# Another global order of steps in an attention and convolution kernel on eight cores

**Profiler page.** The page is one execution under the profiler, slowest core; times in us unless marked ns, Lnnn a source line. Parts: engine busy times, 40 slices in busy tenths (PEclk is TensorE's granted clock), DMA queues, the critical chain, the costliest instruction groups (busy, mean ns, idle before and its releaser), DMA issues.

```text
span 338.2 us, 6457 instructions; the slowest of 8 cores (336.7 to 338.2 us)
## 1 busy us (share of the span) xinstructions
PE 332.2 (98%) x2248; PEld 150.5 (44%) x2248; DVE 282.3 (83%) x526; ACT 234.5 (69%) x346; POOL 141.2 (42%) x146
## 2 busy tenths in 40 slices
PE   8999999999999999999999999989999999999996
PEld 3434433222222323223333543355556568656784
DVE  3688878888887778887789999979999998999974
ACT  3565664656566588978899989968898784755342
POOL 4646620003200023564646695986721042386410
PEclk9888888888888888888899999999999999999999
DMA  5358260010033007203400512332027002300011
GB/s 127 86 116 134 49 123 1 16 36 3 2 18 29 34 32 123 38 1 17 45 20 9 132 26 16 81 80 17 3 65 175 12 2 50 92 2 2 32 34 62
DMA packets 18960, 16.43 MB, mean 49 GB/s; under 512 B 8640, under 2 KB 15088, under 8 KB 18928
## 3 DMA queue, kind: packets, MB, share of 16 engines
q1 hardware_dynamic: 18504, 16.02, 25.4%
q10 hardware_dynamic: 424, 0.00, 0.1%
HBM read 1.76 MB, written 1.05 MB: 8 GB/s over the span
## 4 chain that ended last, share of the span: by engine, by line
PE 85%; SPq 7%; ACT 3%; DVE 2%; issue 2%; DMA 1%; POOL 0%; ACTq 0%; POOLq 0%; DVEq 0%
PE o_ps L1271 16%; PE st L1253 15%; PE mxs L1230 12%; SPq L867 6%; PE misc L1112 5%; PE misc L1230 4%; PE st L1112 3%; PE misc L1080 2%; PE st L1016 2%; PE mxs L1222 2%; PE misc L1206 2%; PE st L1222 2%; PE misc L1095 1%; PE misc L1074 1%; PE st L1140 1%
## 5 line engine op out<-in xcount | busy, mean ns | idle before, releaser
L1000 POOL TENSOR_TENSOR dw<-dw,dw_product 128x448 f32<-128x448 f32 (+3 forms) x94 | 108.7, 1169 | 124.9 <-ACT dw_product L1410 84.9
L1548 DVE TENSOR_REDUCE mx_half<-mxs 128x1 f32<-128x512 f32 x188 | 123.7, 683 | 22.6 <-PE mxs L1230 18.8
L1371 ACT ACTIVATE probs<-st 128x1024 f32<-128x1024 f32 x86 | 85.0, 1023 | 32.2 <-PE st L1253 32.0
L1253 PE MATMUL st<-q_stack,k_stack 99*128 99x512 bf16 (+1 forms) x320 | 78.6, 363 | 0.4 <-DMA q_stack<-mx_part 0.4
L1592 DVE SCALAR_TENSOR_TENSOR dw<-padded,w_dw_sb,dw 128x448 f32<-128x448 f32 (+3 forms) x106 | 69.8, 695 | 1.9 <-POOL dw L1000 0.6
L1230 PE MATMUL mxs<-k_stack,q_stack 96*128 96x512 bf16 x174 | 65.9, 417 | 0.0
L1410 ACT ACTIVATE dw_product<-padded,w_dw_sb 128x448 f32<-128x448 f32 (+3 forms) x94 | 58.4, 662 | 5.2 <-POOL dw L1000 4.8
L1271 PE MATMUL o_ps<-probs,v_sb 128*32 128x512 f32 (+1 forms) x432 | 49.9, 560 | 0.0
L1253 PEld LDWEIGHTS st<-q_stack,k_stack 99*128 99x128 bf16 x320 | 31.9, 102 | 34.2 <-issue 20.7
L1230 PEld LDWEIGHTS mxs<-k_stack,q_stack 96*128 96x128 bf16 x174 | 16.6, 102 | 47.1 <-DVE mx_half L1548 31.8
L1548 DVE TENSOR_REDUCE mx_half<-misc 128x1 f32<-128x512 f32 x45 | 30.8, 685 | 6.6 <-PE misc L1230 5.8
(11 more groups left out here) (245 smaller groups left out, 402.5 us busy)
## 6 DMA issues: line engine op xcount, KB each, us to landing
q_stack<-dw SPq DMA_DIRECT2D x48, 64.0 KB, 2.6
k_stack<-dw SPq DMA_DIRECT2D x24, 128.0 KB, 4.4
k_stack<-padded SPq DMA_DIRECT2D x32, 81.0 KB, 2.1
k_stack<-padded SPq DMA_DIRECT2D x16, 126.0 KB, 2.4
k_stack<-padded SPq DMA_DIRECT2D x16, 72.0 KB, 2.1
x_all<-in_x SPq DMA_DIRECT2D x4, 256.0 KB, 3.7
o_spread<-o_sb SPq DMA_DIRECT2D x24, 32.0 KB, 3.2
out<-x_all SPq DMA_DIRECT2D x3, 256.0 KB, 2.2
```

The costliest lines, as they stand in the source:

```text
L1000: pool.tensor_tensor(acc, acc, dw_product[:, adds % PRODUCTS, 0:n], ALU.add).then_inc(pool_adds, 1)
L1253: ins = pe.matmul(to, k_stack[0:STACK + PARTS, b, quad * QUAD + h, tile(kt)], q_stack[0:STACK + PARTS, hf, quad * QUAD + h, at], start=Tru ...
L1371: act.activation(probs_of(s, i), st[:, heads, :], ACT.Exp, scale=SCALE).then_inc(probs_ready, 1)
L1548: dve.tensor_reduce(mx_half[:, g % 2, at, kh:kh + 1], banks[COUNT.bank[step]], AX.X, ALU.max).then_inc(mx_taken, 1)
```

**Old kernel.**

| | before |
|---|---|
| median of 3 runs | 339.99 us |
| profiled execution, its own time | 339.96 us |
| its span, the slowest core | 338.2 us |
| spans of the eight cores | 336.7 to 338.2 us |
| mean granted clock, all cores | 0.910 to 0.911 |
| busy TensorE, VectorE, ScalarE, GpSimd | 332.2, 282.3, 234.5, 141.2 us |

**Reference program.**

```python
def L0(x, W_proj, b_proj, W_out, b_out):           # x: 16 images, 128 channels, 32 x 32
    xs = x.reshape(b, c, s).transpose(0, 2, 1)      # s = 1024
    q, k, v = split((xs @ W_proj + b_proj).reshape(b, s, 8, 48))
    w = softmax(einsum('bshd,bthd->bsth', q, k) * 0.25, axis=t)
    return einsum('bsth,bthd->bshd', w, v) @ W_out + b_out + xs

def L1(x, w_qkv, w_dw, w_pw, w_proj):
    qkv = conv1x1(x, w_qkv)                         # 384 channels
    agg = conv1x1_48_groups(depthwise5x5(qkv, w_dw), w_pw)
    q, k, v = heads_of_8(concat(qkv, agg)); q, k = relu(q), relu(k); v = v with a row of ones
    out = (v k^T) q                                 # per head; divided by its last row + 1e-15
    return x + conv1x1(out, w_proj)

out = L1(L0(x))
```

**Modification.** Only the text of `SCHEDULE` changes. In the front, load_x.0 and load_x.1 are issued later, `fills.0` stands near the top, the projections `qf`, `k`, `q`, `kf` of image 0 no longer stand in a row but have two to four `mx` between them, and warm matmuls are placed otherwise (22 before, 23 after); the front holds 43 `mx` instead of 42. The author's description says that at most 0.60 of the array is in use in the front's opening, and that fillers are moved back. In the slots the `mx`, the taps, the loads and the small steps are placed anew; up to slot 19 there are 119 `mx` where there were 121. Behind all attention there are 48 `dve` and 31 `pool` taps where there were 54 and 27.

```diff
 # Front.
-load_bias warm*4 load_x.0 warm*5 kf.0.0 k.0.0 qf.0.0 q.0.0 mx load_x.1 mx*3 v.1.0 v.0.0 mx*3 load_rest mx k.0.1 mx*3
-kf.0.1 mx*2 fills.0 mx*2 q.0.1 mx*3 load_stack.0.0.0 warm beff.0.0 w_qkv.0.0 mx*4 k.1.0 mx*3 v.0.1 load_stack.0.1.k
-mx*4 k.1.1 mx*2 fills.1 mx warm*2 v.1.1 load_stack.0.1.0 mx*3 warm*2 mxT.0.0 mx q.1.0 mx warm*2 load_stack.0.0.k mx
-q.1.1 w_proj.0.0 mx_rows.0 mx warm*5 mx*2 warm mx
+warm load_bias warm*3 fills.0 warm*5 kf.0.0 qf.0.0 mx*2 k.0.0 mx*3 q.0.0 load_x.1 mx*3 v.1.0 load_x.0 k.0.1 mx*4
+kf.0.1 mx*3 q.0.1 w_qkv.0.0 mx*2 w_proj.0.0 mx fills.1 mx*3 k.1.0 warm mx*3 load_rest v.1.1 load_stack.0.0.0 mx*3 warm
+mx load_stack.0.1.k mx v.0.0 load_stack.0.1.0 load_stack.0.0.k mx*3 warm pw_full k.1.1 q.1.0 warm*2 mxT.0.0 warm*3 mx
+warm mx_rows.0 warm mx*2 warm v.0.1 mx*2 q.1.1 mx*3 warm*3 mx*3
 # Slot 0.
-scores mx scores warm*2 mx*2 load_stack.0.0.1
+scores scores beff.0.0 mx*2 warm
 # Slot 1.
-scores mx scores mx weigh mx*2 load_stack.1.0.k mx
+scores mx*2 scores weigh mx*2
...
 # Slot 36.
-scores mx wout.0.1 scores mx*2
+scores mx*2 pool.0.0.1 qkv.0.1 mx scores mx
 # Slot 37.
-scores qkv.0.1 dve.0.0.0 mx*2 weigh mx dve.0.1.0 pool.0.1.0*2 rnm.0.2 mx scores mx qkv.0.3 mx
+scores mx dve.0.1.0 rnm.0.2 dve.0.1.0 weigh pool.0.1.0 mx*2 qkv.0.5 scores pool.0.1.0*2 mx*2 mxT.1.1 weigh
...
```

More of the change, by code:

```diff
@@ L195 @@
+kf.0.1 mx*3 q.0.1 w_qkv.0.0 mx*2 w_proj.0.0 mx fills.1 mx*3 k.1.0 warm mx*3 load_rest v.1.1 load_stack.0.0.0 mx*3 warm
+mx load_stack.0.1.k mx v.0.0 load_stack.0.1.0 load_stack.0.0.k mx*3 warm pw_full k.1.1 q.1.0 warm*2 mxT.0.0 warm*3 mx
+warm mx_rows.0 warm mx*2 warm v.0.1 mx*2 q.1.1 mx*3 warm*3 mx*3
 # Slot 0.
-scores mx scores warm*2 mx*2 load_stack.0.0.1
+scores scores beff.0.0 mx*2 warm
 # Slot 1.
-scores mx scores mx weigh mx*2 load_stack.1.0.k mx
+scores mx*2 scores weigh mx*2
 # Slot 2.
-scores scores mx weigh mx*3
+scores scores mx*3 weigh mx*2
@@ L201 @@
 # Slot 3.
-scores scores mx*2 weigh mx*2
[L203 to L220, removed]
+scores scores mx*2 weigh mx
@@ new lines @@
+# Slot 4.
+scores mx scores mx*2 weigh mx*3 load_stack.0.0.1 load_stack.1.1.k
+# Slot 5.
+scores scores mx*2 weigh mx mxT.0.1
+# Slot 6.
+scores mx scores mx weigh
+# Slot 7.
+scores load_stack.0.1.1 mx*2 mx_rows.1 scores mx weigh mx
+# Slot 8.
+scores scores mx*3 weigh o_copy.0 den_out.0 mx*2
+# Slot 9.
+scores scores mx*2 weigh mx*2 load_stack.1.0.k
+# Slot 10.
+scores mx scores mx*2 weigh mx*2 den_inverse.0
+# Slot 11.
+scores load_stack.1.0.0 scores mx*2 weigh mx*3
+# Slot 12.
+scores scores mx*2 weigh mx*2
@@ L221 @@
 # Slot 13.
-scores mx*2 scores mx weigh mx den_inverse.0 den_back.0
+scores mx scores mx*2 weigh
 # Slot 14.
-scores scores padding mxT.0.2 mx*2 weigh*2 mx_rows.2 mx*3 den_spread.0
+scores mxT.0.2 den_back.0 mx_rows.2 scores mx*2 weigh mx
 # Slot 15.
-scores scores mx*2 weigh mx*2
+scores mx scores den_spread.0 mx*2 weigh mx
 # Slot 16.
-scores mx scores mx*2 weigh o_copy.1 mx den_out.1
+scores scores mx*3 weigh o_copy.1
 # Slot 17.
-scores mx*3 scores mx
+scores mx*2 scores mx*2
 # Slot 18.
-scores den_inverse.1 mx weigh*2 den_back.1 normed.0 mx scores mx*3
+scores mx den_out.1 weigh den_inverse.1 den_back.1 mx*2 scores
@@ L233 @@
 # Slot 19.
-scores mx scores weigh
+scores normed.0 den_spread.1 mx*2 weigh mx scores mx
 # Slot 20.
-scores mx*3 weigh den_spread.1 normed.1 scores
+scores load_conv_w mx*2 weigh mx*2 scores mx
 # Slot 21.
-scores mx*2 wout.0.0 mx*2 scores qkv.0.2 load_stack.1.0.0 mx
+scores weigh normed.1 mx*2 wout.0.0 mx*2 padding scores qkv.0.2 mx
 # Slot 22.
-scores mx mxT.0.3 scores mx pool.0.0.1*3 weigh*2 mx_rows.3 mx*2
+scores scores dve.0.0.1 mxT.0.3 mx*2 pool.0.0.1*2 conv_w weigh qkv.0.0 mx*2
 # Slot 23.
-scores scores mx qkv.0.0 mx dve.0.0.1 mx dve.0.0.0 load_stack.1.0.1
+scores scores mx mx_rows.3 mx pool.0.0.1*2 mx pool.0.0.0 weigh*2 mx
@@ L243 @@
 # Slot 24.
-scores pool.0.0.1 weigh pool.0.0.0 mx*2 scores
+scores scores mx*2 qkv.0.4 mx load_stack.1.0.1
 # Slot 25.
-scores load_stack.1.1.k mx*2 weigh mx*2 o_copy.2 pool.0.0.1 qkv.0.4 mx scores mx den_out.2
+scores mx dve.0.0.0 scores mx*2 weigh o_copy.2 mx*2 pool.0.0.0
 # Slot 26.
-scores mx*3 dve.0.0.2 scores mx weigh mx pool.0.0.2*2
+scores scores mx*2 load_stack.1.1.0 weigh mx*2 pool.0.0.0 mx pool.0.0.2
 # Slot 27.
-scores mx pool.0.0.0 scores pool.0.0.1 mx den_inverse.2 mx weigh mx
+scores scores mx*2 weigh pool.0.0.1 mx pool.0.0.1 den_out.2 mx
@@ L251 @@
 # Slot 28.
-scores mx scores mx*2 weigh dve.0.0.1 pool.0.0.0 pool.0.0.1 mx*3
+scores scores den_inverse.2 den_back.2 dve.0.0.2 mx pool.0.0.2 pool.0.0.1 mx*2 weigh*2 pool.0.0.1*2 mx*2
 # Slot 29.
-scores load_stack.1.1.0 scores mx weigh mx*2 pool.0.0.2*2
+scores mx*2 weigh mx pool.0.0.2 scores pool.0.0.2 w_pw.0.0 mx
 # Slot 30.
-scores scores mxT.1.0 mx mx_rows.4 pool.0.0.2*2 dve.0.0.0 weigh*2 den_back.2 mx*2
+scores mx mxT.1.0 scores weigh pool.0.0.2 mx
 # Slot 31.
-scores scores mx*2 pool.0.0.1*2 weigh den_spread.2 pool.0.0.0 mx*3 weigh o_copy.3 mx den_out.3
+scores mx*2 den_spread.2 scores mx weigh normed.2 mx*2 pool.0.0.2 pool.0.0.1 mx weigh o_copy.3 mx mx_rows.4
@@ L259 @@
 # Slot 32.
-scores mx scores mx rnm.0.1 mx*2 pool.0.0.2 den_inverse.3
+scores scores pool.0.0.2 mx*2 dve.0.0.1 den_out.3 rnm.0.1
 # Slot 33.
-scores scores mx*2 pool.0.0.1 weigh pool.0.0.0 normed.2 mx den_back.3 rnm.0.0
+scores mx den_inverse.3 mx scores weigh pool.0.0.2 dve.0.0.1 mx*2 rnm.0.0 mx
 # Slot 34.
-scores mx pool.0.0.2 mx scores mx weigh mx*2 pool.0.0.0 mx
+scores pool.0.0.0 mx load_stack.1.1.1 mx*2 pool.0.0.2 weigh pool.0.0.0 mx*2 den_back.3 scores mx pool.0.0.0*2
 # Slot 35.
-scores scores mx den_spread.3 normed.3 weigh mx pool.0.0.2*3
+scores den_spread.3 mx*2 weigh scores pool.0.0.0*2 normed.3 mx*2 warm wout.0.1
@@ L267 @@
 # Slot 36.
-scores mx wout.0.1 scores mx*2
+scores mx*2 pool.0.0.1 qkv.0.1 mx scores mx
 # Slot 37.
-scores qkv.0.1 dve.0.0.0 mx*2 weigh mx dve.0.1.0 pool.0.1.0*2 rnm.0.2 mx scores mx qkv.0.3 mx
+scores mx dve.0.1.0 rnm.0.2 dve.0.1.0 weigh pool.0.1.0 mx*2 qkv.0.5 scores pool.0.1.0*2 mx*2 mxT.1.1 weigh
 # Slot 38.
-scores mx scores mxT.1.1 weigh pool.0.1.0*2 mx*3 weigh mx pool.0.1.0 load_stack.1.1.1
+scores scores mx*2 qkv.0.3 pool.0.0.2 mx
 # Slot 39.
-scores mx scores mx rnm.0.3 mx*2 dve.0.0.1 pool.0.0.1 weigh mx_rows.5
+scores mx scores mx_rows.5 mx*2 dve.0.0.0 pool.0.1.0 weigh mx rnm.0.3 mx dve.0.0.0 pool.0.0.0
@@ L275 @@
 # Slot 40.
-scores mx*2 pool.0.0.0 mx pool.0.1.0 weigh o_copy.4 mx*2 scores mx
+scores scores pool.0.0.0 pool.0.1.0 mx*3 weigh*2 o_copy.4 mx
 # Slot 41.
-scores dve.0.1.0 pool.0.1.0*2 load_conv.0 rvk.0.0 mx pool.0.0.1 scores mx
+scores scores dve.0.0.1 mx*2 pool.0.1.0 rvk.0.0 mx
 # Slot 42.
-scores w_pw.0.0 den_out.4 mx*2 weigh pool.0.0.0*2 mxT.1.2 mx dve.0.1.0 scores
+scores mx pool.0.1.0 load_conv.0 scores mx mxT.1.2 pool.0.0.0 weigh den_out.4 weigh dve.0.1.0 pool.0.1.0 weigh mx
+dve.0.0.1 mx*2
@@ L281 @@
 # Slot 43.
-scores den_inverse.4 pool.0.0.0 mx pool.0.0.0 weigh dve.0.1.0 conv.0.8 mx pool.0.0.0 mx scores
+scores scores dve.0.0.1 pool.0.0.1 pool.0.0.2 conv.0.8 den_inverse.4 mx*2 pool.0.1.0
 # Slot 44.
-scores mx pool.0.0.0 mx weigh mx*2 den_back.4 mx dve.0.1.0 dve.0.0.2 dve.0.0.0*2 dve.0.1.0 pool.0.1.0 scores
+scores scores mx*2 weigh pool.0.0.2 pool.0.0.0 mx*2 pool.0.0.0 mx
 # Slot 45.
-scores mx mx_rows.6 qkv.0.5 pool.0.1.0 scores pool.0.0.0 mx den_spread.4 pool.0.0.2 weigh conv.0.9 mx
+scores dve.0.0.2 scores mx pool.0.1.0*2 conv.0.9 pool.0.1.0 mx*2
@@ L287 @@
 # Slot 46.
-scores mx load_conv.1 rlin.0.1 pool.0.0.2 scores pool.0.0.1 pool.0.0.0 mx weigh mx*2
+scores den_back.4 pool.0.0.0 rlin.0.1 scores mx*2 weigh mxT.1.3 pool.0.0.2
 # Slot 47.
-scores scores mx pool.0.0.1*2 mxT.1.3 dve.0.1.1 weigh*3 mx*2 pool.0.1.1 o_copy.5 den_out.5
+scores scores mx*2 dve.0.0.1 pool.0.0.1 weigh mx_rows.6
 # Slot 48.
-scores scores pool.0.0.2 mx*2 rlin.0.0 den_inverse.5
+scores scores mx*2 rlin.0.0 pool.0.0.0 load_conv.1 weigh*2 mx*3 pool.0.1.1 o_copy.5 pool.0.0.0
 # Slot 49.
-scores mx*2 dve.0.0.2 weigh pool.0.1.1 conv.0.10 mx normed.4 dve.0.0.2 dve.0.1.0 pool.0.0.1 scores
+scores dve.0.0.2 pool.0.0.2 weigh dve.0.1.1 den_out.5 den_inverse.5 pool.0.1.0 conv.0.10 pool.0.0.2 den_spread.4 mx
@@ L295 @@
+scores pool.0.0.1*2
 # Slot 50.
-scores mx pool.0.0.1*2 pool.0.0.0 conv.0.11 pool.0.1.2 den_back.5 den_spread.5 mx*2 scores
+scores normed.4 pool.0.0.0 pool.0.0.2 den_back.5 den_spread.5 mx*2 conv.0.11 mx scores mxT.1.4 mx_rows.8 pool.0.1.1
+weigh mx
 # Slot 51.
-scores warm mxT.1.4 weigh mx*2 pool.0.0.1 scores rlin.0.2 mx_rows.8 normed.5 weigh*2 mx_rows.7 o_copy.6 pool.0.0.2
-dve.0.1.2 pool.0.1.2 pool.0.1.1 mx*2 wout.1.0 pool.0.0.2 dve.0.0.1 mx
+scores mx scores normed.5 rlin.0.2 dve.0.1.0 pool.0.0.2 mx mx_rows.7 pool.0.1.2 weigh pool.0.1.1 weigh o_copy.6
@@ L300 @@
+dve.0.0.1 wout.1.0
 # Slot 52.
-scores scores mx warm dve.0.1.0 qkv.1.0
+scores scores mx*2 qkv.1.0 mx
 # Slot 53.
-scores pool.1.0.0 mx scores weigh mx*2 qkv.1.3
```

(40 more changed lines are left out.)

**Forecast.** The prediction took TensorE to set the pace, at a granted clock of 0.81 from 11 to 171 us. It summed 340.0 - 1.9 (later clock fall) + 0.4 (later chains, displaced fillers) = 338.5 us, range 334.5 to 342.0 us.

**After the run.** The kernel now needs 3.3% less time.

The kernel after took 328.84 us (median of 9 runs, 327.64 to 329.17) against 340.04 us for the kernel before, measured beside it. The ratio is 0.9668, with a 95% interval of 0.9647 to 0.9689: 3.3% faster. Two of the ten runs of the kernel before were slow (349.1 and 370.4 us) and do not enter the ratio. The profiled execution took 329.17 us. The range given ahead, 334.5 to 342.0 us, does not hold it.

A forecast was written before the change was run, and what follows sets the result against it.

The forecast's parts named there:

- The order has little idle time to win, so the clock is the term that counts: Whole kernel: TensorE idles only about 1.6 us, 1.5 us and 2.7 us in three stretches, so its granted clock matters most.
- Four full-array fp32 projections back to back stand just ahead of the fall, and spreading them holds it off: Front: four 512-column projections, 1.0 us each, precede the clock's fall; spread between 32-row maxima, they delay it about 10 us.
- I expect the fall about 10 us later, and the recovery in the same place: TensorE's clock: drop to 0.81 comes 10 us later than 11 us, recovery stays at 171 us; gain 1.9 us.
- if the clock held through the whole front, at most 4.7 us: Front: with no clock drop there, VectorE, busy 26.3 of 31 us, limits the gain to 4.7 us; sets the low bound.
- Later chains and displaced fillers give back about 0.4 us: Later start of key and query chains, and fillers in slots with busy VectorE, cost about 0.4 us.
- The clock falls at 11 us anyway, and recovers later: Rival: fall unchanged, recovery 10 us after 171 us, costing 1.9 us, 341.9 us; chance of slower by over 0.2%: 0.32.

**Why the prediction was wrong.**

The prediction was 338.5 us, between 334.5 and 342.0; measured were 328.8 us. The direction was right. The main cause of the outcome is one: the opening of the new front does not bring TensorE's clock down to 0.81 at 10 to 11 us, and the clock then never goes there for the rest of the kernel. Before, some 160 us (11 to 171 us) ran at 0.81. With ScalarE's fill step alone moved ahead of the first projections, nothing changed in TensorE's order and 340.0 us became 317.6 us.

- "The order has little idle time to win, so the clock is the term that counts": right. The slots in their new order under the old front took 345.9 us, slower than before; the new front with the old slots took 328.0 us.
- "Four full-array fp32 projections back to back stand just ahead of the fall, and spreading them holds it off": spreading is a sufficient cause, since in the kernel before it alone gave 320.3 us; the first two projections, `kf` and `qf`, still stand side by side in it, and only `k` and `q` are spread. It was half of it, though. I had not seen that moving `fills.0` up makes TensorE pause, and that this alone is enough as well.
- "I expect the fall about 10 us later, and the recovery in the same place": this is the step that failed. It took the fall for an effect of the load of the moment, which would come a little later all the same. The delay was put at 10 us, worth 1.9 us. In fact there is no fall at all, and the whole stretch at 0.81 was at stake. The bound "if the clock held through the whole front, at most 4.7 us" failed with it, as it stopped at 42 us. The rows had the size of the other case: 129 us of TensorE work at 0.81 from 42 to 171 us are 104.5 us at full clock, with VectorE busy for 103.9, an estimate of some 24 us for the slots before 171 us alone. The kernel before with nothing but its opening softened, in three ways, gained 19.7 to 22.4 us.
- "Later chains and displaced fillers give back about 0.4 us": far too small. The change gave back 11.3 us (328.8 against the 317.6 us of the kernel before with its fill step moved). Most of it is a second term that the prediction did not have: in the new front some cores drop to 0.50 for 3.4 to 13.6 us, behind a pause of TensorE (1.88 us on core 5, as ScalarE first fills for 3.6 us). That costs the slowest core 6.9 us against a core of the same run that stayed at 1.00. What brings the 0.50 was not isolated. The fill step moved alone and the spreading alone left every core of their profiled runs at 1.00 through the opening; in one further run with the fill step moved a core had a mean clock of 0.995. The rest is the order itself, in slots and front alike. Cores with a mean clock of 1.000 ended at 313.9 to 316.7 us in the kernel before (there were eight such cores), at 318.7 to 319.7 us with the new slots behind the old front, at 317.9 to 320.1 us with the new front and the old slots, and at 320.2 to 322.2 us in the kernel after. What in the order costs this was not followed further.
- "The clock falls at 11 us anyway, and recovers later", the way to 341.9 us: did not happen. Its second half would not have come either: with the new slots behind the old front the clock came back at 169.4 to 170.2 us, and at 170.4 to 171.6 us in the kernel before.

Of the Trainium skill, the page "TensorE: Matmul & The Clock Gate", Part 1, has a note on a peak-current limiter which takes the whole die to 13/16 of the clock within about 5 to 20 us of a third core on it starting dense matmuls, "and holds it while the load lasts". The level (0.81) and the time of the fall (10 to 11 us) agree with the trace of before. The rest does not: the clock came back at 170.4 to 171.6 us with TensorE still counted busy, and cores of one die went different ways (below). The advice in the same note, to budget 1.95 GHz for sustained dense work on all cores, does not hold here: with the fill step moved, the eight cores had mean clocks of 0.999 to 1.000 over their 314 to 316 us, TensorE busy 128.7 of the 129 us from 42 to 171 us on core 0. Where the page and the measurement differ, the measurement decides.

**What to carry to other kernels.**

Look for a step in the granted clock early in the trace of an all-core kernel, and treat what TensorE did just before it as the suspect. It can decide the clock of the next 160 us: one pause of 0.3 to 1.7 us ahead of the fourth projection, made by moving one step of ScalarE, or a few maxima on 32 rows between the projections, was worth 20 to 22 us of 340. When a term of a prediction is a state of the chip, work out both ends, that it comes later and that it never comes, before giving a range. Look for the 0.50 level too, on every core and behind TensorE's pauses: in the kernel after it took 6.9 us of the gain back.

**What the runs showed of the hardware that was not expected.**

**The 0.81 level has a memory, and its length did not follow the load.** The same slots in the same order ran from 42 to 171 us at 0.81 or at 1.00, depending on what TensorE did ahead of 11 us. Once down, the clock came back after nearly the same time on all sixteen cores of two profiled runs, the kernel before and the new slots behind the old front, although these do different work at 170 us. The times are read from windows of 0.1 us:

```
cores                            0      1      2      3      4      5      6      7
before: falls at, us          11.4   11.1   10.0   10.3   10.6   10.4   11.1   10.9
before: lasts, us            160.3  160.3  161.3  161.3  160.0  160.0  159.6  159.6
new slots: falls at, us       10.4   10.2   10.8   10.6    9.5    9.7   10.7   10.5
new slots: lasts, us         159.4  159.4  159.4  159.4  159.9  159.9  159.3  159.3
```

In these two runs, which share the old front, the loss was thus close to a fixed price for one event in the opening: some 160 us at 0.81. What ends it was not tried.

**It strikes pairs of cores.** In one execution of the kernel before (339.53 us) the eight cores ended like this:

```
core          0      1      2      3      4      5      6      7
span, us    337.5  337.8  315.1  313.9  315.9  314.9  336.8  337.2
mean clock  0.911  0.911  1.000  1.000  1.000  0.998  0.911  0.911
```

```profile
6.79 1.02 PE L1016 MATMUL st<-x_all,conv_w 128*128 128x512 f32 x2
9.68 2.12 PE L1226 MATMUL mxs<-probs 32*128 32x512 f32 x4 [1.88 <-ACT probs L1298]
11.74 2.08 PE L1020 MATMUL st<-x_all,conv_w 128*128 128x512 f32 x2
13.74 1.22 PE L1226 MATMUL o_ps<-probs 32*128 32x512 f32 x1
```

A projection takes 2.08 us instead of 1.02 us, and the level stays at 0.50 from 11 to 23 us although TensorE is busy 12.0 of those 12 us. In the openings, and at 45 us with the new slots behind the old front, each of the sixteen cores at 0.50 had paused for 1.06 to 3.10 us, 0.2 to 5.4 us before the fall. The length of the pause does not sort the cores: core 0 paused 1.76 us and lost clock, core 4 paused 2.46 us and did not. Nor are maxima on 32 rows behind the pause enough: with the spread opening alone each core paused 0.90 or 0.91 us ahead of them and none dropped, and the four cores at 45 us had maxima on 96 rows behind it. Which cores are struck changes from run to run, and single cores are, not pairs.
